# First attention of a two-layer cross-attention kernel: contiguous token tiles, row maxima turned by TensorE, key sums beside the value products

## The chip, the cores and the metric

The kernel runs on the 8 NeuronCores of one Trainium2 chip, one program on all of them, without traffic between cores. A core has TensorE (matmul; PE in the profile, its weight loads PEld), VectorE (DVE), ScalarE (ACT), GpSimd (POOL) and SyncE (SP, whose queue issues the DMAs). The metric is device time in microseconds of the slowest core. Before the change it is 896.93 us (median of 3 runs, 895.95 to 898.21).

## What is computed

Two layers, each a cross-attention and a feed-forward part, on x (2 x 512 x 1024) with a context (2 x 1024 x 1024). The change touches only the first attention. Cut to that:

```python
xn = rmsnorm(layernorm(x)) * ln_w
q = xn @ wq.T            # 32 heads of 32
k = ctx @ wk.T           #  8 key heads of 32, each used by 4 query heads
v = ctx @ wv.T
scores = q @ k.T / sqrt(32)              # 512 tokens x 1024 keys per head
out = softmax(scores, over keys) @ v
x = x + out @ wo.T
```

Then come the first feed-forward part (a base matrix and 8 LoRA experts, two chosen per token), the second attention (32 heads of 128) and the second feed-forward part. Everything is float32; where accuracy allows, a float32 product is made of three fp32r matmuls of high and low parts.

## The kernel before

Each core holds one batch of 512 tokens and works the first attention by **group** g of 8 (one key head, four query heads j). Per group two passes over the scores are made.

**Maxima.** For each head j, each of 4 token tiles t and each half of the keys, one matmul (`max_scores0`, L921; 32 items per group) puts a tile of scores, 128 tokens x 512 keys, into one of three PSUM banks, and VectorE takes the row maximum (`max0`, L1740). The stationary operand is the query tile. Token tile t holds tokens t, t+4, t+8, ..., so its weight load reads every fourth float of a row of `qp`. Item n may be written when the reduce of item n-3 is done.

**Joining.** When the 32 items of a group are reduced, `join_max0` (L1744 to L1755) takes the maximum of the two halves negated, once rounded to fp32r (high) and once in full, and subtracts: the low part. This is 128 partitions x 16 numbers each. It is called in `stream0` of VectorE after item k = 1 of the next group. `pack_max` (L621 to L626) on SP waits for it, stores both to DRAM (`max0s`), waits for the store, and loads them back as rows 96 and 97 of the queries `qp`, so that the second pass subtracts the maximum inside its matmul (98 rows instead of 96, the keys have ones there).

**Exponentials.** Per group 16 steps i = 4u + j (u: 256 keys, two chunks). A step issues two score matmuls (`scores0`, L956, transposed: 128 keys x 512 tokens), ScalarE exponentiates each (L1379) into one of twelve rooms `room0`, and between the two score matmuls go maxima items of later groups (`ahead0`: items 2i+12 and 2i+13, so that group g+1's last 20 items and group g+2's first 12 run in group g; in group 6 only steps 0 to 9 have any, in group 7 none). Score chunk n waits for the exponential of chunk n-3 (six banks instead of three near the end, `st_bank`).

**Value episodes and key sums.** At steps 3, 7, 11 and 15 TensorE multiplies 256 keys of exponentials with the values of the four heads (`pv0`, L977): 8 float32 matmuls with 32 output columns each, four side by side in the array (16 MATMUL records). The denominators come from a second kind, `pair_sums` (L995, also 16 records): GpSimd adds the exponentials of two u (`add_pair`, L1596, four adds of 128 x 1024 into `esum`, which is free again after the L995 that read it), and TensorE sums them against ones. They run at step `PAIR_AT` = 13 (pair 0 of this group) and step `LATE_AT` = 5 (pair 1 of the group before). An exponential of step i needs the room of twelve steps earlier, which pv0 and the pair add must have read. Then ScalarE copies the sums out (`sums0`), SP takes them through DRAM, VectorE inverts, GpSimd scales (`scale0`). Of the last group, VectorE adds pair 0 itself (L1794), and u = 2 and 3 are summed directly (L983).

The first 44 maxima items run earlier, one after every third matmul of the query projection (`early0`, groups 2 to 7 of it).

The order on every engine is the order of the program; SP's order is the loop at L670: pack_k and pack_q of group g+2, store_sums, load_sums, pack_max(g+1), store_inverses, load_inverses.

Of the kernel before, what the change touches and what calls it, by code (L numbers as in the profile page):

```python
# [25 lines left out]
P = 128  # L26
# [128 lines left out]
def block_program(nc, x_in, ctxT, w_kv0, w_kv1, wq0, wo0, lnw, wbase, bbase, a0, b0, wr0,  # L155
                  wq1, wo1, aw, bw, wr1, keysT, out):
    ctx = ExitStack()
    with ctx:
# [9 lines left out]
        sum0s = nc.dram_tensor("sum0s", [KV0, R0 * T], F32).ap()  # L168
        max0s = nc.dram_tensor("max0s", [KV0, 2 * R0, T], F32).ap()
        inv0s = nc.dram_tensor("inv0s", [KV0, R0 * T], F32).ap()  # L170
# [45 lines left out]
        nm0 = sb("nm0", [P, R0 * TT], F32)  # L216
        nmp = sb("nmp", [P, 2 * R0, TT], F32R)
        sum0 = sb("sum0", [P, R0 * T // P], F32)
# [48 lines left out]

        graw_x = x[:, 1, :]
        qtok = x[:, 2, :].rearrange("p (a n) -> p a n", a=2)
        rb1 = x[:, 3, 0:T]  # L270
# [7 lines left out]
        q_bank = lambda u: QB if u > 0 else TB1[0]  # L278
        SB0 = 0
        OB0, RB0 = 6, 7  # L280

# [42 lines left out]
        v1_landed = [sem(f"v1_landed{i}") for i in range(C1 // VG)]  # L324
        m_stored = sem("m_stored")
        m_packed = [sem(f"m_packed{i}") for i in range(2)]
        ones0_laid = sem("ones0_laid")
        ones_laid = sem("ones_laid")
        s0_ready = sem("s0_ready")
        mx0_done = sem("mx0_done")  # L330
        nm_hi = sem("nm_hi")
        nm_found = sem("nm_found")
# [124 lines left out]
        def ahead0(g, i):  # L457
            places = [2 * i + 12, 2 * i + 13]
            return [(g + 1 + k // NI0, k % NI0) for k in places if g + 1 + k // NI0 < KV0]

        EARLY0 = 4
# [58 lines left out]
        def _(sp):  # L520
# [100 lines left out]
            def pack_max(g):  # L621
                wait(nm_lo, g + 1)
                sp.dma_start(max0s[g].rearrange("k (n t) -> n k t", t=TT), nmp[:, :, :].bitcast(F32)).then_inc(m_stored, 16)
                wait(m_stored, (g + 1) * 16)
                sp.dma_start(qp[NK0:NK0 + 2, g % 3, :, :].rearrange("r j n -> r (j n)").bitcast(F32),
                             max0s[g].rearrange("(r j) n -> r (j n)", r=2)).then_inc(m_packed[g % 2], 16)  # L626

# [185 lines left out]
        def _(pe):  # L813
# [98 lines left out]
            def max_scores0(g, k):  # L912
                j, t, half = k // (2 * TT), k // 2 % TT, k % 2
                if t == 0 and half == 0:
                    pe.wait_ge(q_packed[g % 2][j], (g // 2 + 1) * 48)
                    if j == 0:
                        pe.wait_ge(k_packed[g % 2], (g // 2 + 1) * 48)
                        if g == 0:
                            wait_acc(A_Q0 + 2)
                pe.wait_ge(mx0_done, item0(g, k) + (2 if g * NI0 + k < NE0 + 2 else 1))  # L920
                pe.matmul(ps[:, item_bank(g, k), :], qp[0:NK0, g % 3, j, :].rearrange("p (n t) -> p t n", t=TT)[:, t, :],  # L921
                          kp[0:NK0, g % 3, half * 512:(half + 1) * 512], start=True, stop=True).then_inc(s0_ready, 1)

            def stream0(items):
                for g, k in items:
                    max_scores0(g, k)

            for g in range(KV0):
# [20 lines left out]
            def scores0(g, j, u, i):  # L949
                if j == 0 and u == 0 and i == 0:  # L950
                    pe.wait_ge(m_packed[g % 2], (g // 2 + 1) * 16)
                c, n = 2 * u + i, chunk0(g, j, u, i)
# [34 lines left out]
            def pair_sums(g, p):  # L987
                pe.wait_ge(pair_added, R0 * (pair0(g, p) + 1))
                if p == 0:
                    pe.wait_ge(ones0_laid, 1)  # L990
                    if g > 0:
# [7 lines left out]

            PAIR_AT, LATE_AT = 13, 5  # L1000

            wait_acc(A_Q0 + 6)
            for g in range(KV0):
                for i in range(GT):
# [4 lines left out]
                    scores0(g, j, u, 1)  # L1009
                    stream0(ahead[1:2])  # L1010
                    if j == R0 - 1 and (g > 0 or u > 0):
                        pv0(*((g, u - 1) if u > 0 else (g - 1, UT - 1)))
                    if g < KV0 - 1 and i == PAIR_AT:
                        pair_sums(g, 0)
                    if g > 0 and i == LATE_AT:
                        pair_sums(g - 1, 1)
                    if g == KV0 - 1 and i == PAIR_AT:
                        pair_sums(g, 0)
# [284 lines left out]
        def _(sc):  # L1303
# [96 lines left out]
            for g in range(KV0):  # L1400
                for i in range(GT):
# [3 lines left out]
                    if g > 0 and i == 4:  # L1405
                        out0(g - 1)
                    if g > 0 and i == 6:
                        sums0(g - 1)
# [230 lines left out]
        def _(v):  # L1639
# [103 lines left out]
            def join_max0(g):  # L1743
                v.wait_ge(mx0_done, item0(g, 2 * GT) + 3)  # L1744
                v.sem_inc(dve_steps, 1)
                halves = half0[:, g % 2, :, :, :].rearrange("p j t a -> p (j t) a")
                high = nmp[:, 0:R0, :].rearrange("p j t -> p (j t)")
                v.tensor_reduce(high, halves, X, ALU.max, negate=True).then_inc(nm_hi, 1)
                v.tensor_reduce(nm0[:, :], halves, X, ALU.max, negate=True).then_inc(nm_found, 1)
                v.wait_ge(nm_hi, g + 1)  # L1750
                v.sem_inc(dve_steps, 1)
                v.wait_ge(nm_found, g + 1)
                v.sem_inc(dve_steps, 1)
                v.tensor_tensor(nmp[:, R0:2 * R0, :].rearrange("p j t -> p (j t)").bitcast(F32), nm0[:, :], high.bitcast(F32),
                                ALU.subtract).then_inc(nm_lo, 1)  # L1755

# [3 lines left out]
            def stream0(items):  # L1760
                for g, k in items:
# [3 lines left out]
                    if k == 2 * GT - 1 and g == KV0 - 1:  # L1765
                        join_max0(g)

            for g in range(KV0):
# [269 lines left out]
```

## Time and profile before

| What | Value |
|---|---|
| Median of 3 runs | 896.93 us |
| The profiled execution | 897.49 us; span of its slowest core 895.7 us, cores 888.5 to 895.7 |
| PE busy, whole span | 859.0 us, 96% |
| DVE, ACT, POOL busy | 459.1, 433.5, 453.6 us |
| Granted TensorE clock | 0.992 (mean of the slowest core), 1.00 in every stretch from 0 to 400 us |
| Chain that ended last | PE 86%; lines 921, 956, 977 and 995 hold 8, 7, 6 and 3% |
| First attention, main loop | from 111.84 us (first score matmul) to 332.73 us (output product) |

A timeline row gives the start, the duration, engine, line, operation, tiles and count; rows of the same kind that follow each other are merged, and what stands in brackets is the idle time before and who ended it. Matmuls are pipelined, so their recorded durations overlap; distances between starts are what counts.

### The profile page before, as it was taken

The page shows a single profiled execution, that of the slowest core. Times are in us where ns is not written, and L with a number is a line of the kernel's source. Part 1 is how long each engine was busy: PE and PEld are TensorE (multiplying, and loading weights), DVE is VectorE, ACT ScalarE, POOL GpSimd, SP SyncE. Part 2 cuts the span into 40 slices and gives each one's busy share as a digit, 9 for nine tenths or more (in the row PEclk, how much of TensorE's full clock was granted, in tenths as well). Part 3 has the DMA queues.
Part 4 walks back from the last instruction along what each step waited for, and adds up shares of the span by engine and source line. Part 5 has one row for each costly group of instructions (what it writes and reads, how often), then busy time and mean ns, then how long its engine had stood idle before and what let it go on. Part 6 is the DMA issues. An engine that isn't in the chain of part 4 may idle for free.

```text
span 895.7 us, 11787 instructions; the slowest of 8 cores (888.5 to 895.7 us)
## 1 busy us (share of the span) xinstructions
PE 859.0 (96%) x4382; PEld 647.3 (72%) x4382; DVE 459.1 (51%) x694; ACT 433.5 (48%) x684; POOL 453.6 (51%) x215
## 2 busy tenths in 40 slices
PE   7999999999999999999999999976999999998987
PEld 6988865555555348888788888765788888887865
DVE  2446887777767336733305140253554555555653
ACT  3252176556665754314211151556476676664742
POOL 5744357676676804327243224537073573562645
PEclk9999999999999999999999999999899999999999
DMA  8665222211220035424521167598258558555352
GB/s 214 191 204 138 71 56 54 67 40 33 67 67 14 15 88 166 160 59 144 185 94 48 53 215 221 185 295 226 64 164 225 152 162 226 154 150 133 94 153 71
DMA packets 83353, 114.61 MB, mean 128 GB/s; under 512 B 20528, under 2 KB 42288, under 8 KB 83280
## 3 DMA queue, kind: packets, MB, share of 16 engines
q1 hardware_dynamic: 83296, 113.86, 44.2%
q8 instruction: 35, 0.57, 0.3%
q14 instruction: 22, 0.18, 0.1%
HBM read 92.58 MB, written 14.96 MB: 120 GB/s over the span
## 4 chain that ended last, share of the span: by engine, by line
PE 86%; DMA 4%; POOL 3%; ACT 2%; DVE 2%; SPq 2%; issue 1%; POOLq 0%; ACTq 0%; DVEq 0%
PE ps L816 18%; PE ps L818 18%; PE ps L817 18%; PE ps L921 8%; PE ps L956 7%; PE ps L977 6%; PE ps L945 4%; PE ps L995 3%; DMA x<-in_wq_dram 1%; DMA graw_more<-in_wq_dram 1%; POOL gl L1551 1%; PE ps L879 1%; POOL xl L1551 1%; DMA graw<-in_w_kv_dram 1%; SPq L587 1%
## 5 line engine op out<-in xcount | busy, mean ns | idle before, releaser
L1551 POOL TENSOR_TENSOR gl<-graw,gh 128x1024 fp32r<-128x1024 f32 (+1 forms) x81 | 167.9, 2074 | 287.6 <-ACT gh L1306 287.6
L1740 DVE TENSOR_REDUCE half<-ps 128x1 f32<-128x512 f32 x256 | 161.1, 683 | 55.6 <-PE ps L921 55.1
L1306 ACT ACTIVATE gh<-graw 128x1024 fp32r<-128x1024 f32 (+1 forms) x82 | 76.6, 935 | 197.1 <-PE ps L818 177.2
L1379 ACT ACTIVATE ex<-ps 128x512 f32<-128x512 f32 x176 | 92.3, 609 | 49.4 <-PE ps L956 49.1
L921 PE MATMUL ps<-kp,qp 96*128 96x512 f32 x256 | 109.3, 427 | 0.1
L956 PE MATMUL ps<-qp,kp 98*128 98x512 f32 x256 | 102.7, 421 | 0.6 <-ACT ex L1379 0.6
L1670 DVE TENSOR_TENSOR pl<-ps,ph 128x512 fp32r<-128x512 f32 x96 | 65.5, 686 | 71.8 <-ACT ph L1306 71.8
L1306 ACT ACTIVATE ph<-ps 128x512 fp32r<-128x512 f32 x96 | 57.3, 598 | 89.2 <-PE ps L945 89.1
L921 PEld LDWEIGHTS ps<-kp,qp 96*128 96x128 f32 x256 | 79.2, 310 | 17.5 <-DVE half L1740 5.9
L1873 DVE TENSOR_REDUCE nmax<-ps 128x1 f32<-128x1536 f32 x32 | 56.3, 1758 | 52.3 <-PE ps L818 52.3
L956 PEld LDWEIGHTS ps<-qp,kp 98*128 98x128 f32 x256 | 48.6, 192 | 42.3 <-issue 21.0
L945 PE MATMUL ps<-ident,e 128*128 128x128 f32 x384 | 57.4, 273 | 1.4 <-ACT e L1476 1.4
L945 PEld LDWEIGHTS ps<-ident,e 128*128 128x128 f32 x384 | 47.9, 141 | 14.1 <-issue 2.0
L1596 POOL TENSOR_TENSOR esum<-ex 128x1024 f32<-128x1024 f32 x20 | 47.1, 2384 | 17.1 <-PE ps L995 16.6
L1670 DVE TENSOR_TENSOR al<-act,ah 128x512 fp32r<-128x512 f32 (+1 forms) x18 | 25.7, 1430 | 51.0 <-ACT ah L1306 50.9
L1476 ACT ACTIVATE e<-ps,nmax 128x1536 f32<-128x1536 f32 x32 | 49.2, 1537 | 3.5 <-DVE nmax L1873 3.5
L1551 POOL TENSOR_TENSOR xl<-graw,xh 128x1024 fp32r<-128x1024 f32 x11 | 26.4, 2398 | 45.5 <-ACT xh L1306 45.5
L816 PE MATMUL ps<-gh,xh 128*128 128x512 f32 x120 | 47.6, 397 | 0.9 <-POOL gl L1551 0.9
L818 PE MATMUL ps<-gh,xl 128*128 128x512 f32 x120 | 46.8, 390 | 0.0
L817 PE MATMUL ps<-gl,xh 128*128 128x512 f32 x120 | 46.8, 390 | 0.0
L1596 POOL TENSOR_TENSOR esum<-more,ex 128x1024 f32<-128x1024 f32 x15 | 35.4, 2384 | 21.4 <-PE ps L995 21.4
L816 PE MATMUL ps<-ch,gh 128*128 128x512 f32 x96 | 38.1, 396 | 6.5 <-DVE cl L1652 6.5
(253 smaller groups left out, 1993.0 us busy)
## 6 DMA issues: line engine op xcount, KB each, us to landing
graw<-in_wq_dram SPq DMA_DIRECT2D x24, 512.0 KB, 4.6
graw<-in_wo_dram SPq DMA_DIRECT2D x24, 512.0 KB, 4.5
craw<-in_ctxT_dram SPq DMA_DIRECT2D x15, 512.0 KB, 4.6
graw<-in_w_kv_dram SPq DMA_DIRECT2D x24, 256.0 KB, 2.7
qp<-qh SPq DMA_DIRECT2D x64, 64.0 KB, 2.0
graw<-in_wbase_dram SPq DMA_DIRECT2D x8, 512.0 KB, 3.3
graw<-in_w_kv_dram SPq DMA_DIRECT2D x8, 512.0 KB, 4.5
x<-in_wq_dram SPq DMA_DIRECT2D x8, 512.0 KB, 4.4
```

What stands on the lines that cost most here:

```text
L816: pe.matmul(o, wh, mh, start=start, stop=False, skip_group_check=not check)
L817: pe.matmul(o, wh, ml, start=False, stop=False, skip_group_check=not check)
L818: return pe.matmul(o, wl, mh, start=False, stop=stop, skip_group_check=not check)
L921: pe.matmul(ps[:, item_bank(g, k), :], qp[0:NK0, g % 3, j, :].rearrange("p (n t) -> p t n", t=TT)[:, t, :], kp[0:NK0, g % 3, half * 512:(h ...
L945: tr = pe.transpose(ps[:, bank, t * P:(t + 1) * P], e[:, t, c * P:(c + 1) * P], ident[:, :])
L956: pe.matmul(ps[:, st_bank(n), :], kp[0:NK0 + 2, g % 3, c * P:(c + 1) * P], qp[0:NK0 + 2, g % 3, j, :], start=True, stop=True).then_inc(st_ ...
L1306: return sc.activation(o, i, ACT.Copy, scale=scale)
L1379: sc.activation(room0(g, j, u)[:, i * T:(i + 1) * T], ps[:, st_bank(c), :], ACT.Exp).then_inc(exp0_done, 1)
L1551: return po.tensor_tensor(o, i, h.bitcast(F32), ALU.subtract)
L1596: po.tensor_tensor(esum[:, j, :], room0(g, j, 2 * p), room0(g, j, 2 * p + 1), ALU.add).then_inc(pair_added, 1)
L1670: return v.tensor_tensor(o, i, h.bitcast(F32), ALU.subtract)
L1740: v.tensor_reduce(half0[:, g % 2, j, t, half:half + 1], ps[:, item_bank(g, k), :], X, ALU.max).then_inc(mx0_done, 1)
```

## The change

- Token tile t now holds tokens 128t to 128t+127. The weight load of L921 reads 128 neighbouring floats.
- `join_max0` makes only the full negated maximum `nm0` (128 x 16).
- New on TensorE, `turn_max0`: one transpose of `nm0` against the identity, to 16 partitions x 128, into bank 7 (the key sums' bank; bank 3 for group 0). It stands at step 12 (`TURN_AT`) after the second maxima item, for group 0 in the early stage after item (1, 5).
- New on VectorE, `split_max0`: copy from PSUM to the high part (16 x 128), wait, subtract to the low part. It follows item k = 5 (`TURN0`) of the next group, where before the whole join followed k = 1. The join stays there.
- `pack_max` is two DMAs from SBUF to row 96 and row 97 of `qp`; the pass through DRAM and the wait in between go.
- `PAIR_AT` goes from 13 to 15 and `LATE_AT` from 5 to 7, so that key sums follow directly on a pv0 (the last group keeps 13). ScalarE's `sums0` moves from step 6 to step 8. The first key sums of a group also wait for the split, which reads the same bank.

```diff
-        nmp = sb("nmp", [P, 2 * R0, TT], F32R)
+        nmr = [gh_more[0:R0 * TT, i * P:(i + 1) * P] for i in range(2)]
+        NM_BANK0 = 3
+        nm_bank = lambda g: NM_BANK0 if g == 0 else RB0
+        TURN0, TURN_AT = 5, 12
             def pack_max(g):
                 wait(nm_lo, g + 1)
-                sp.dma_start(max0s[g].rearrange("k (n t) -> n k t", t=TT), nmp[:, :, :].bitcast(F32)).then_inc(m_stored, 16)
-                wait(m_stored, (g + 1) * 16)
-                sp.dma_start(qp[NK0:NK0 + 2, g % 3, :, :].rearrange("r j n -> r (j n)").bitcast(F32),
-                             max0s[g].rearrange("(r j) n -> r (j n)", r=2)).then_inc(m_packed[g % 2], 16)
+                for r in range(2):
+                    sp.dma_start(qp[NK0 + r:NK0 + r + 1, g % 3, :, :].rearrange("r j (t n) -> r (j t) n", n=P).bitcast(F32),
+                                 nmr[r].bitcast(F32)).then_inc(m_packed[g % 2], 16)
@@ max_scores0
-                pe.matmul(ps[:, item_bank(g, k), :], qp[0:NK0, g % 3, j, :].rearrange("p (n t) -> p t n", t=TT)[:, t, :],
+                pe.matmul(ps[:, item_bank(g, k), :], qp[0:NK0, g % 3, j, t * P:(t + 1) * P],
                           kp[0:NK0, g % 3, half * 512:(half + 1) * 512], start=True, stop=True).then_inc(s0_ready, 1)
@@ stream0 of TensorE
+                    if (g, k) == (1, TURN0):
+                        turn_max0(0)
+            def turn_max0(g):
+                if g == 0:
+                    wait_acc(A_Q0 + 1 + NM_BANK0)
+                pe.wait_ge(nm_found, g + 1)
+                pe.transpose(ps[0:R0 * TT, nm_bank(g), 0:P], nm0[:, :], ident[:, :]).then_inc(nm_turned, 1)
@@ scores0
-                    pe.wait_ge(m_packed[g % 2], (g // 2 + 1) * 16)
+                    pe.wait_ge(m_packed[g % 2], (g // 2 + 1) * 32)
@@ pair_sums
+                if p == 0:
+                    pe.wait_ge(nm_lo, min(g + 2, KV0))
-            PAIR_AT, LATE_AT = 13, 5
+            PAIR_AT, LATE_AT = 15, 7
@@ main loop of TensorE, after stream0(ahead[1:2])
+                    if i == TURN_AT and g + 1 < KV0:
+                        if g > 0:
+                            pe.wait_ge(row0_out, g)
+                        turn_max0(g + 1)
-                    if g == KV0 - 1 and i == PAIR_AT:
+                    if g == KV0 - 1 and i == 13:
                         pair_sums(g, 0)
@@ main loop of ScalarE
-                    if g > 0 and i == 6:
+                    if g > 0 and i == 8:
                         sums0(g - 1)
@@ join_max0, VectorE
-                high = nmp[:, 0:R0, :].rearrange("p j t -> p (j t)")
-                v.tensor_reduce(high, halves, X, ALU.max, negate=True).then_inc(nm_hi, 1)
                 v.tensor_reduce(nm0[:, :], halves, X, ALU.max, negate=True).then_inc(nm_found, 1)
+            def split_max0(g):
+                rows = ps[0:R0 * TT, nm_bank(g), 0:P]
+                if g > 0:
+                    v.wait_ge(m_packed[(g - 1) % 2], ((g - 1) // 2 + 1) * 32)
+                v.wait_ge(nm_turned, g + 1)
+                v.tensor_copy(nmr[0], rows).then_inc(nm_hi, 1)
                 v.wait_ge(nm_hi, g + 1)
                 v.sem_inc(dve_steps, 1)
-                v.wait_ge(nm_found, g + 1)
-                v.sem_inc(dve_steps, 1)
-                v.tensor_tensor(nmp[:, R0:2 * R0, :].rearrange("p j t -> p (j t)").bitcast(F32), nm0[:, :], high.bitcast(F32),
-                                ALU.subtract).then_inc(nm_lo, 1)
+                v.tensor_tensor(nmr[1], rows, nmr[0].bitcast(F32), ALU.subtract).then_inc(nm_lo, 1)
@@ stream0 of VectorE
                     if k == 2 * GT - 1 and g == KV0 - 1:
                         join_max0(g)
+                        split_max0(g)
+                    if k == TURN0 and g > 0:
+                        split_max0(g - 1)
```

## Rows read from the trace of the kernel before

**Rows 1.** Timeline, group 3: a stretch of 16 matmuls; start, duration, engine, line.

```profile
208.82 0.50 PE L956 MATMUL ps<-qp,kp 98*128 98x512 f32 x1
...
209.59 3.68 DVE L1740 TENSOR_REDUCE half<-ps 128x1 f32<-128x512 f32 x6 [1.45 <-PE ps L921]
...
212.73 0.31 PEld L921 LDWEIGHTS ps<-kp,qp 96*128 96x128 f32 x1 [0.18 <-DVE half L1740]
...
213.28 1.92 PE L977 MATMUL ps<-ex,v 128*32 128x512 f32 x16
```

**Rows 2.** Timeline, just behind: a stretch of 8, key sums, the next stretch.

```profile
215.13 0.50 PE L956 MATMUL ps<-qp,kp 98*128 98x512 f32 x1
...
217.21 1.92 PE L995 MATMUL ps<-esum,ones 128*32 128x512 f32 x16
...
219.07 0.50 PE L956 MATMUL ps<-qp,kp 98*128 98x512 f32 x1
```

**Rows 3.** Timeline, end of the loop: two sets of narrow matmuls in direct succession.

```profile
325.73 1.92 PE L977 MATMUL ps<-ex,v 128*32 128x512 f32 x16
...
327.47 1.90 PE L983 MATMUL ps<-ex,ones 128*32 128x512 f32 x16
```

**Rows 4.** Page, costliest groups: line, engine, shapes, count, busy us, mean ns, idle.

```profile
L921 PEld LDWEIGHTS ps<-kp,qp 96*128 96x128 f32 x256 | 79.2, 310 | 17.5 <-DVE half L1740 5.9
```

**Rows 5.** Timeline, group 7: a weight load behind a wait, then a narrow set.

```profile
308.40 0.19 PEld L956 LDWEIGHTS ps<-qp,kp 98*128 98x128 f32 x1 [0.30 <-ACT ex L1379]
...
308.83 0.16 PEld L977 LDWEIGHTS ps<-ex,v 128*32 128x32 f32 x8 [0.25 <-ACT ex L1379]
```

**Rows 6.** Timeline, PE in the early stage: two maxima items, 16 matmuls apart.

```profile
84.43 0.40 PE L921 MATMUL ps<-kp,qp 96*128 96x512 f32 x1
...
88.20 0.39 PE L921 MATMUL ps<-kp,qp 96*128 96x512 f32 x1
```

**Rows 7.** Timeline, PE in the output product: 12 matmuls apart.

```profile
349.90 0.39 PE L816 MATMUL ps<-gh,ah 128*128 128x512 f32 x1
...
352.62 0.39 PE L816 MATMUL ps<-gh,ah 128*128 128x512 f32 x1
```

**Rows 8.** Timeline, DVE: the end of the first join in the main loop.

```profile
128.13 0.18 DVE L1749 TENSOR_REDUCE nm<-half 128x16 f32<-128x32 f32 x1
...
128.47 0.18 DVE L1754 TENSOR_TENSOR nmp<-nm,nmp 128x16 f32<-128x16 f32 x1 [0.17 <-DVE nm L1749]
```

**Rows 9.** Groups of instructions with shapes kept apart, DVE, whole span.

```profile
L1754 DVE TENSOR_TENSOR nmp<-nm,nmp 128x16 f32<-128x16 f32 x8 | 7.2, 904 | 1.3 <-DVE nm L1749 1.3
...
L1964 DVE COPY q16T<-ps 48x128 f32<-48x128 f32 x1 | 0.3, 282 | 0.8 <-PE ps L1266 0.8
```

**Rows 10.** Timeline, PE: four transposes of 128 x 128 among wide matmuls.

```profile
437.15 0.60 PE L1081 MATMUL ps<-ident,gwide 128*128 128x128 f32 x4
...
437.82 0.39 PE L817 MATMUL ps<-gl,xh 128*128 128x512 f32 x1
```

**Rows 11.** DMA issues, 60 to 330 us: count, KB each, median us to landing.

```profile
qp<-qh SPq DMA_DIRECT2D x64, 64.0 KB, 2.0
...
max0s<-nmp SPq DMA_DIRECT2D x8, 16.0 KB, 3.5
```

**Rows 12.** Timeline, end of group 6: score stretches without maxima.

```profile
299.46 0.96 PE L956 MATMUL ps<-qp,kp 98*128 98x512 f32 x3
...
301.16 1.92 PE L995 MATMUL ps<-esum,ones 128*32 128x512 f32 x16
...
303.30 7.07 POOL L1596 TENSOR_TENSOR esum<-more,ex 128x1024 f32<-128x1024 f32 x3 [3.60 <-PE ps L995]
...
303.63 2.07 ACT L1379 ACTIVATE ex<-ps 128x512 f32<-128x512 f32 x4 [1.48 <-PE ps L956]
```

**Rows 13.** Timeline, group 7: its first stretch and its late key sums.

```profile
306.64 1.46 PEld L956 LDWEIGHTS ps<-qp,kp 98*128 98x128 f32 x7 [0.92 <-DMA qp<-max0s]
306.64 2.26 PE L956 MATMUL ps<-qp,kp 98*128 98x512 f32 x8
...
312.74 1.92 PE L995 MATMUL ps<-esum,ones 128*32 128x512 f32 x16 [0.87 <-POOL esum L1596]
```

More of the change, by code:

```diff
@@ L168, in block_program @@
         sum0s = nc.dram_tensor("sum0s", [KV0, R0 * T], F32).ap()
-        max0s = nc.dram_tensor("max0s", [KV0, 2 * R0, T], F32).ap()
         inv0s = nc.dram_tensor("inv0s", [KV0, R0 * T], F32).ap()
@@ L216, in block_program @@
         nm0 = sb("nm0", [P, R0 * TT], F32)
-        nmp = sb("nmp", [P, 2 * R0, TT], F32R)
+        to_align = sb("to_align", [P, 2 * R0, TT], F32)
         sum0 = sb("sum0", [P, R0 * T // P], F32)
@@ L324, in block_program @@
         v1_landed = [sem(f"v1_landed{i}") for i in range(C1 // VG)]
-        m_stored = sem("m_stored")
         m_packed = [sem(f"m_packed{i}") for i in range(2)]
@@ L330, in block_program @@
         mx0_done = sem("mx0_done")
+        nm_turned = sem("nm_turned")
         nm_hi = sem("nm_hi")
```

## The prediction

> **What bounds the kernel now.** I read the page first: PE is busy 96% of the span, the others about half, and the chain that ended last is 86% PE. Then the stretches of 20 us over the first attention: PE fills each from 111.84 to 300 us, at a granted clock of 1.00. So the question is what the time between two PE starts consists of, and for that the timeline is the view. The main loop is strikingly regular: wide matmuls (L956 and L921 in turn) in stretches of 8 or 16, and between them sets of narrow ones (L977 or L995).
>
> A stretch of 8 takes 2.08 us from its first start to the set behind it (217.21 - 215.13), a set with the way back to wide matmuls 1.86 us (219.07 - 217.21) [rows 2]. Eight more matmuls at the pace of 0.236 us [rows 6] would make 3.97 us of a stretch of 16. It takes 4.46 us (213.28 - 208.82) [rows 1]: 0.49 us is a stall, and the rows show whose. VectorE starts its first reduce 0.77 us into the stretch and does six in 3.68 us, with one lasting 0.68 us, so a new one every 0.60. PE makes a maxima item every 0.47 us. There are three banks, so the eighth item waits for the fifth reduce, which ends at 0.77 + 4 x 0.60 + 0.68 = 3.85; the eighth weight load begins at 3.91 (212.73). In stretches of 8, with four items, VectorE never gets in the way. The 13 stretches of this kind from 123 to 298 us are alike within 0.02 us, except the last, where maxima run out.
>
> A full group (1 to 5) is thus 4 x 2.08 + 2 x 4.46 + 6 x 1.86 = 28.4 us, all on the path.
>
> **The change, part by part.**
>
> Moving the key sums. L995 from step 13 to 15 and from 5 to 7 joins two sets. The second of two sets in succession costs 1.74 us (327.47 - 325.73) [rows 3] in place of 1.86, and the two stretches of 8 at its sides become one of 16: the seam saved is 2 x 2.08 + 2 x 1.86 = 7.88 against an unstalled 3.97 + 3.60 = 7.57. But a stretch of 16 has the VectorE stall: 4.46 + 3.60 = 8.06. So this step alone **costs** 0.18 us each time instead of gaining 0.31.
>
> Contiguous weight loads. L921's load takes 310 ns [rows 4], a contiguous one of about the same size 190 ns [rows 5]. Where is that on the path? Behind a VectorE wait the load is exposed: from load start to the next set 0.55 us with L921 (212.73 to 213.28) [rows 1], 0.43 us with L956 (308.40 to 308.83) [rows 5]. So every stalled stretch of 16 loses 0.12 us and takes 4.34. Where PE runs freely the load lies under the matmul before it. There the pace is the same 0.236 us when every fourth matmul is an L921 (88.20 - 84.43 over 16) [rows 6] as when every second is. Products without L921 go at 0.227 us (2.72 over 12) [rows 7]. The 9 ns between them do not grow with the share of strided loads, and I put them down to the waits that these streams carry, not to the stride: no gain.
>
> The Trainium skill speaks for a larger gain: its page Advanced Engine Details and Errata, section Memory Cachelines, says that SBUF reads which touch a new 16-byte line with each access pay a penalty, and a step of four floats is that. The load's own 310 against 190 ns agrees; what it would give the path is the second rival below.
>
> The turn. One transpose of 16 columns. Four transposes and one wide matmul take 0.67 us (437.82 - 437.15) [rows 10], so four cost 0.44 and one between 0.1 and 0.44, more if 16 columns count as another shape of the array (0.3, the seam above). In the main loop it lies in the stretch of steps 12 to 15, which VectorE stretches beyond it: nothing. For group 0 it lies bare in the query projection: I take 0.35 us. Its waits are met: nm_found dates from step 10, row0_out from step 8.
>
> The split. VectorE copies 128 elements out of PSUM (282 ns for such a copy) [rows 9], waits 0.16 us for itself (128.31 to 128.47) [rows 8], and subtracts 128 (the like again); with the overlap of neighbours that is about 0.65 us. Its place matters more than its size: the old join fell behind the sixth item of a stretch, after the fifth reduce on which the eighth item waits, and so cost nothing. The split stands behind the second item of the stretch of steps 12 to 15 and pushes the fifth reduce. That stretch becomes 4.34 + 0.65 = 4.99 us, and 3.97 us of PE work plus the turn stays below it. A gain is excluded, since nothing leaves this stretch for it; its upper bound is the old subtraction, 904 ns on average and up to 1.92 us beside GpSimd [rows 9]. I stay near the low end since it now reads PSUM. What is queued behind it are the next reduces, and PE behind them.
>
> The DRAM pass. Two DMAs from SBUF (2.0 us for a larger copy of this kind) replace 3.5 us and a load [rows 11]. The result is wanted at the first score of the next group. The split ends 2.65 us into the stretch, the DMAs land some 3 us later, and 4.99 + 3.60 us pass until they are needed: hidden, as it was (only group 7 shows a wait, 0.92 us where 0.84 is usual) [rows 13]. SP loses a 3.5 us wait ahead of store_inverses; those still wait for VectorE at step 15.
>
> A full group then is 4 x 4.34 + 0.65 + 2 x 1.86 + 2 x 3.60 = 28.93, **+0.53 us**; five of them +2.65. Group 0 has only the second merge: 4.99 + 3.60 - 7.88 = +0.71, less 0.12 for each of two other stalled stretches: +0.47. Group 6: one stretch -0.12, the first merge 4.34 + 3.60 - 7.88 = +0.06, and at steps 12 to 15 only scores, four of which take 1.70 us (301.16 - 299.46) behind ScalarE, which does one in 0.49 us (2.07 for four) [rows 12]. Eight take 1.70 + 4 x 0.49 = 3.66, so 7.26 against 7.12: about 0 in all with the wait of group 7 gone.
>
> Group 7 is where the moved key sums meet GpSimd. The four adds of pair 1 of group 6 cannot start before L995 of its pair 0 has freed `esum`; they now start 2.1 us after L995's start at step 13 (303.30 - 301.16) [rows 12], take 9.43 us (7.07 for three), and L995 waits for them even now (0.87 us at 312.74) [rows 13]. Without maxima PE is fast here (eight scores in 308.83 - 306.64 = 2.19 us) [rows 5, 13]: 2.19 + 1.86 + 2.19 + 1.74 = 7.98 us after the group's start it reaches step 7's key sums. The adds begin when the group does, at 0.23, and end at 9.66. Now: 6.10 us to L995, 1.86, four scores 1.14, 1.86 = 10.96 us until step 8. Then: 9.66 + 1.86 = 11.5. **+0.6 us**, where without the adds it would be -1.1. In the full groups the same adds have 14 us and stay hidden.
>
> Sum: 0.35 + 0.47 + 2.65 + 0 + 0.6 = **+4.1 us**. The profiled execution took 897.5, so 901.6 by its own clock; it lies 0.6 above the median, and I forecast **901.0 us** against 896.93.
>
> **The rivals.** A, the forecast: VectorE paces all stretches of 16. 899.5 to 903.
>
> B, the stride sets the pace. If contiguous loads bring 0.227 us, the early stage (44 items in 176 matmuls) gains 1.5 us, and the first reduce of each stretch may start up to 0.12 earlier, 24 stretches, 2.9 at most. That gives 896.6 to 899.5, say 898. For it: the two paces [rows 6, 7]. Against: the pace ignores how many loads are strided. The skill's cacheline sentence belongs here.
>
> C, the split is held by GpSimd as the subtraction was: 904 - 177 = 0.73 us more in six stretches, +4.4, 905.4. For it: the spread of L1754 [rows 9]. Against: copies from PSUM show no such spread.
>
> D, faster: the stall is not VectorE's pace but the exposed load behind each wait. With 0.19 us loads PE would keep up, stretches of 16 fall to 3.97, and a group to 4 x 3.97 + 10.92 = 26.8, 1.6 less; with six such groups and the price of the turn some 8 us: 889. It decides if more than 2 of the 4.1 us vanish this way, that is if a stalled stretch falls under 4.2. Against it: six reduces follow each other without a gap [rows 1], so VectorE is full.
>
> **How the numbers follow.** A 0.50, B 0.27, C 0.13, D 0.10. The range 895.5 to 905.5 takes A, B and most of C, and leaves D out. 0.3% (2.7 us, about what a measurement of this kernel can tell from no change) puts the borders at 894.2 and 899.6. Slower: nearly all of A and C less what A's low edge loses, 0.58; same: B and that edge, 0.31; faster: D and a little, 0.11.
>
> **What would show it.** Stretches of 16 at 4.3 us everywhere, about 5.0 at steps 12 to 15; sets of 3.6; the load of L921 at 0.19; pace 0.235 in the early stage; in group 7 a wait of L995 for POOL of 1.7 us; no wait for qp. It would be wrong if free stretches ran at 0.227, if the split lasted over 1 us, or if the double sets cost more than 3.6.

## The result and the profile after

The changed kernel took 901.68 us (median of 20 executions). Against the kernel before in the same comparison (897.17 us) the ratio is 1.004 (95% interval 1.0028 to 1.0051), so it is 0.4% slower. Four of the 20 executions, and one of the kernel before, fell in a slower state with a lower granted clock on some cores; the ratio leaves them out, and the other 16 have a median of 901.1 us. The forecast was 901.0 us, and slower the likeliest sign. The profiled execution took 899.7 us (before 897.49). One pair of executions is weak evidence on the whole, since the slowest cores differ. The main loop is not: from the first to the last score matmul it takes 213.2 to 213.5 us on every core before and **217.9 to 218.0 after, +4.4**. I read the rest from that.

The page, costliest groups (line, engine, shapes, count, busy us, mean ns, idle and its releasers). L926 and L1761 are what L921 and L1740 were:

```profile
L926 PEld LDWEIGHTS ps<-kp,qp 96*128 96x128 f32 x256 | 48.2, 188 | 27.7 <-DVE half L1761 17.0
L1761 DVE TENSOR_REDUCE half<-ps 128x1 f32<-128x512 f32 x256 | 160.4, 682 | 62.7 <-PE ps L926 62.5
```

The load fell from 310 to 188 ns [rows 4], 31 us of weight loading in all. On the path little of it shows (run 1 below).

The timeline of a full group on core 0 (start, duration, engine, line, the idle time before and who ended it), PE first, then VectorE in the stretch of steps 12 to 15:

```profile
196.96 0.50 PE L971 MATMUL ps<-qp,kp 98*128 98x512 f32 x1
...
203.16 0.50 PE L971 MATMUL ps<-qp,kp 98*128 98x512 f32 x1
...
207.54 1.05 PE L992 MATMUL ps<-ex,v 128*32 128x512 f32 x6
...
217.35 0.50 PE L971 MATMUL ps<-qp,kp 98*128 98x512 f32 x1
...
222.29 0.63 PE L992 MATMUL ps<-more,v 128*32 128x512 f32 x3
...
225.86 0.50 PE L971 MATMUL ps<-qp,kp 98*128 98x512 f32 x1
```

```profile
218.12 1.29 DVE L1761 TENSOR_REDUCE half<-ps 128x1 f32<-128x512 f32 x2 [1.27 <-PE ps L926]
219.33 0.27 DVE L1775 CAST gh_more<-ps 16x128 fp32r<-16x128 f32 x1
219.74 0.28 DVE L1778 TENSOR_TENSOR gh_more<-ps,gh_more 16x128 fp32r<-16x128 f32 x1
219.95 3.65 DVE L1761 TENSOR_REDUCE half<-ps 128x1 f32<-128x512 f32 x6
```

A stretch of 16 takes 4.38 us (207.54 - 203.16; 4.46 in [rows 1]), the one of steps 12 to 15 4.94 (222.29 - 217.35), two sets in succession 3.57 (225.86 - 222.29). The group is 225.86 - 196.96 = 28.90 us, where 28.40 stood before. Between the reductions lie 0.62 us of split (219.95 - 219.33), and with them the stretch is longer by 0.56.

Not in the sum of the prediction is group 6, ScalarE's copy of the key sums (L1419), now in a stretch whose maxima run out (ScalarE first, then PE):

```profile
299.42 0.59 ACT L1419 COPY row<-ps 128x512 f32<-128x512 f32 x1
299.89 2.10 ACT L1400 ACTIVATE more<-ps 128x512 f32<-128x512 f32 x4
```

```profile
300.57 1.48 PE L971 MATMUL ps<-qp,kp 98*128 98x512 f32 x3 [0.36 <-ACT more L1400]
301.98 1.92 PE L992 MATMUL ps<-ex,v 128*32 128x512 f32 x16
```

PE waits for exponentials queued behind that copy; the stretch takes 4.15 us where the last one before took 3.65. Group 7, PE and then GpSimd:

```profile
311.06 2.26 PE L971 MATMUL ps<-qp,kp 98*128 98x512 f32 x8
...
320.80 1.92 PE L1012 MATMUL ps<-esum,ones 128*32 128x512 f32 x16 [1.49 <-POOL esum L1617]
322.66 0.73 PE L971 MATMUL ps<-qp,kp 98*128 98x512 f32 x2
```

```profile
311.35 7.10 POOL L1617 TENSOR_TENSOR esum<-more,ex 128x1024 f32<-128x1024 f32 x3 [3.85 <-PE ps L1012]
318.40 2.35 POOL L1617 TENSOR_TENSOR esum<-last,ex 128x1024 f32<-128x1024 f32 x1
```

The adds end at 320.75 and the key sums start there. Step 8 comes 11.60 us after the group's start (10.96 before).

By group, from one first score matmul to the next: group 0 +0.4 (26.3 us), groups 1 to 5 +2.8 (144.8 against 5 x 28.40), group 6 +0.50 (27.38 against 26.88), group 7 to the output product +0.66 (26.75 against 26.09). That is the 4.4. The times before are those of core 7, which the rows ahead of the prediction show; those after are of core 0.

The early stage went the other way. From its first maxima item to its last it took 40.42 us before and 40.23 us after, with the turn of group 0 in it (core 0 of both): 0.19 us less.

### The profile page after: what moved, and what is told of

Its sections match the earlier page's. It is cut to its first block, busy times and chain, and to the rows that moved or that the text cites. A ratio compares the mean times of both kernels' runs of the same rounds, so it can differ in the third digit from the quotient of the medians.

```text
span 897.9 us, 11808 instructions; the slowest of 8 cores (890.9 to 897.9 us)
## 1 busy us (share of the span) xinstructions
PE 858.2 (96%) x4390; PEld 628.7 (70%) x4390; DVE 452.8 (50%) x694; ACT 432.2 (48%) x684; POOL 453.0 (50%) x215
## 4 chain that ended last, share of the span: by engine, by line
PE 84%; ACT 4%; DVE 3%; POOL 3%; DMA 3%; issue 2%; SPq 1%; POOLq 0%; ACTq 0%; DVEq 0%
PE ps L821 19%; PE ps L823 19%; PE ps L822 19%; PE ps L992 6%; PE ps L971 5%; PE ps L926 5%; PE ps L960 4%; PE ps L1012 3%; DVE half L1761 1%; ACT ex L1400 1%; DMA x<-in_wq_dram 1%; DMA graw_more<-in_wq_dram 1%; PE ps L884 1%; POOL xl L1572 1%; POOL esum L1617 1%
## 5 line engine op out<-in xcount | busy, mean ns | idle before, releaser
L1761 DVE TENSOR_REDUCE half<-ps 128x1 f32<-128x512 f32 x256 | 160.4, 682 | 62.7 <-PE ps L926 62.5
L926 PE MATMUL ps<-kp,qp 96*128 96x512 f32 x256 | 107.6, 420 | 2.3 <-DVE half L1761 2.2
L926 PEld LDWEIGHTS ps<-kp,qp 96*128 96x128 f32 x256 | 48.2, 188 | 27.7 <-DVE half L1761 17.0
L822 PE MATMUL ps<-gl,xh 128*128 128x512 f32 x120 | 46.8, 390 | 0.0
```

What stands on the lines that cost most here:

```text
L822: pe.matmul(o, wh, ml, start=False, stop=False, skip_group_check=not check)
L926: pe.matmul(ps[:, item_bank(g, k), :], qp[0:NK0, g % 3, j, t * P:(t + 1) * P], kp[0:NK0, g % 3, half * 512:(half + 1) * 512], start=True, ...
L1761: v.tensor_reduce(half0[:, g % 2, j, t, half:half + 1], ps[:, item_bank(g, k), :], X, ALU.max).then_inc(mx0_done, 1)
```

## The experiments

The theory: VectorE's rate paces every stretch of 16, the split adds itself to one stretch per group, and the key sums where they now stand cost more than the sets in succession save. The rivals: the stride sets PE's pace; GpSimd holds up the split. Each kernel below was compared with the kernel before on the same chip. The loop is that of core 0, unless a range is given; the changed kernel's is 217.9 us.

**1. The stride back, all else as changed.**

```diff
-                pe.matmul(ps[:, item_bank(g, k), :], qp[0:NK0, g % 3, j, t * P:(t + 1) * P],
+                pe.matmul(ps[:, item_bank(g, k), :], qp[0:NK0, g % 3, j, :].rearrange("p (n t) -> p t n", t=TT)[:, t, :],
```

> The changed kernel with the weight loads of the maxima items strided by four floats again (the layout no longer fits the query order, so row maxima land at the wrong tokens: part of the softmax's guard is wrong, the amount of work is the same). Measure: the main loop from the first to the last score matmul, 217.9 us in the changed kernel on every core, 213.5 before. Theory (VectorE paces every stretch of 16 wide matmuls, and the load matters only where it is exposed behind VectorE's wait): stalled stretches go from 4.34 back to 4.46 us, 25 of them, so the loop grows by 3.0 us to 220.9 and the time by the same; the early stage goes from 0.233 to 0.235 us per matmul, 0.3 us. Rival (the stride sets the pace of wide matmuls): stretches of 16 fall behind by up to 16 x 9 ns = 0.14 us more each, loop 224 or more, early stage 1.5 us longer. Rival (the DRAM pass or the turn cost the time): no change here.

Loop 220.4 us; ratio 1.0069 (1.0047 to 1.009). The load of its page:

```profile
L926 PEld LDWEIGHTS ps<-kp,qp 96*128 96x128 f32 x256 | 79.4, 310 | 21.5 <-DVE half L1761 10.4
```

Its stretches take 4.46 and 5.07, the changed kernel's 4.35 and 4.95. So contiguous loads bring 0.12 us a stretch, 2.5 us in the loop, all of it behind waits. The early stage's pace is 0.2344 to 0.235 us here and 0.233 in the changed kernel; 0.227 did not come. The second rival falls.

**2. The moved key sums alone, on the kernel before.**

```diff
-            PAIR_AT, LATE_AT = 13, 5
+            PAIR_AT, LATE_AT = 15, 7
...
-                    if g == KV0 - 1 and i == PAIR_AT:
+                    if g == KV0 - 1 and i == 13:
...
-                    if g > 0 and i == 6:
+                    if g > 0 and i == 8:
```

> The kernel before with one part of the change: key sums at steps 15 and 7 instead of 13 and 5 and ScalarE's copy of the sums at step 8, nothing else. Theory: each of 12 merged places costs 0.18 us (a stretch of 16 at 4.46 and a set of 3.60 against 7.88), group 6 loses 0.14 and 0.5 us to ScalarE (its copy now falls into a stretch that ScalarE paces), group 7 loses 0.6 us to GpSimd's late adds. Loop 213.5 + 3.4 = 216.9 us, time near 900.6. Rival (a saved seam is a gain, and the loss of the change comes from turn and split): 12 x 0.31 us less, loop 209.8, time near 893.5.

The expectation missed by far: ratio 1.0322 (1.0284 to 1.0361), 929.7 us, and a loop of 235 to 246 us. Core 7, VectorE, then GpSimd, then PE:

```profile
164.12 4.89 DVE L1754 TENSOR_TENSOR nmp<-nm,nmp 128x16 f32<-128x16 f32 x1 [0.17 <-DVE nm L1749]
168.94 2.47 DVE L1740 TENSOR_REDUCE half<-ps 128x1 f32<-128x512 f32 x4
```

```profile
159.60 7.08 POOL L1596 TENSOR_TENSOR esum<-ex,more 128x1024 f32<-128x1024 f32 x3 [4.92 <-PE ps L995]
166.65 2.33 POOL L1596 TENSOR_TENSOR esum<-ex,last 128x1024 f32<-128x1024 f32 x1
```

```profile
169.67 0.62 PE L921 MATMUL ps<-kp,qp 96*128 96x512 f32 x1 [3.06 <-DVE half L1740]
```

A subtraction of 16 numbers in each partition lasts 4.89 us and ends (169.01) when GpSimd's four adds do (168.98). In the kernel before it took 0.90 us on average [rows 9]: with the key sums at step 13 the adds start earlier, and are nearly over when the join comes. Of the 40 subtractions of groups 2 to 6 on the eight cores, 34 took 4.85 to 4.90 us and passed the end of two adds like this one; six ended after 0.20 to 0.25 us, with the add then running. PE then idles 3.06 us, and what follows is the granted clock (the time windows of PE: stretch, busy, clock, DMA share):

```profile
165.00:170.00 5.00, 1.94 (x12) 1.00 0.02 3
170.00:175.30 5.30, 5.30 (x17) 0.55 0.11 6
175.30:180.00 4.70, 4.70 (x34) 0.79 0.20 39
```

0.55 is close to the lower of the clock's two levels, 1.2 of 2.4 GHz, for most of a stretch; a pair of wide matmuls takes 0.85 us there in place of 0.47. One wait thus costs more than its own length. The two parts of the change are not independent: the old subtraction, all in SBUF, makes the move of the key sums dear. Run 3 puts that condition back into the changed kernel.

**3. The subtraction's operands in SBUF, all else as changed.**

```diff
-                v.tensor_tensor(nmr[1], rows, nmr[0].bitcast(F32), ALU.subtract).then_inc(nm_lo, 1)
+                v.tensor_tensor(nmr[1], nmr[0].bitcast(F32), nmr[0].bitcast(F32), ALU.subtract).then_inc(nm_lo, 1)
```

> The changed kernel, with the subtraction of the split reading its high part twice from SBUF (its result is zero, so the low part of the maxima is left out) instead of the maxima in PSUM. Theory: in the kernel with the old turn and the key sums moved, the subtraction with both operands and its result in SBUF took 4.89 us and ended when GpSimd's run of four additions did; if it is the SBUF operands that GpSimd holds up, the subtraction here takes over 1 us in most groups, up to the end of GpSimd's run, and the stretch of steps 12 to 15 grows from 4.95 to 6.3 us or more: the time 5 to 12 us above that of the changed kernel. Rival: it was held by its shape or its place in the old turn; then the subtraction stays near 0.28 us and the time at that of the changed kernel.

Ratio 1.0144 (1.0116 to 1.0173), loop 227.1. All instructions of the line in this kernel (min/median/max), then in the changed kernel:

```profile
L1778 DVE TENSOR_TENSOR gh_more<-gh_more x8: 280/1200/2428, 107.9 to 314.6; 16x128 fp32r<-16x128 f32 x8
```

```profile
L1778 DVE TENSOR_TENSOR gh_more<-ps,gh_more x8: 278/278/279, 108.1 to 305.2; 16x128 fp32r<-16x128 f32 x8
```

One of them beside GpSimd, VectorE first:

```profile
161.86 1.20 DVE L1778 TENSOR_TENSOR gh_more<-gh_more 16x128 fp32r<-16x128 f32 x1
```

```profile
155.86 4.72 POOL L1617 TENSOR_TENSOR esum<-ex,more 128x1024 f32<-128x1024 f32 x2
160.53 2.39 POOL L1617 TENSOR_TENSOR esum<-ex,last 128x1024 f32<-128x1024 f32 x1
```

The last add ends at 162.92, the subtraction at 163.06. One operand in PSUM is what keeps the split at 0.28 us: all eight lie within 1 ns, and six of them fall beside running adds. The third rival falls for this kernel, and its mechanism is real.

It would have cost 9.2 us in the loop (227.1 against 217.9) and not the 4.4 that the prediction gave it, since the clock falls too: on core 0 PE waits 1.30 to 1.32 us for VectorE in four of five full groups, and behind three of these waits the granted clock is 0.66 or 0.67 over the next 5 us (16 narrow matmuls in 3.53 us instead of 1.92 behind the one at 163.72).

The Trainium skill, page Advanced Engine Details and Errata, section VectorE Performance Modes, says that VectorE's second SBUF port is shared with GpSimd and that instructions using it block each other; these rows agree. The one held ends with an add and does not run at a reduced rate beside it; with which add differs. Here it is the one that runs. In run 2 it was mostly the last of the four, past the end of two others, but at the join of group 7 it was on every core the one that ran (core 0; two more adds follow):

```profile
320.97 1.19 DVE L1754 TENSOR_TENSOR nmp<-nm,nmp 128x16 f32<-128x16 f32 x1 [0.17 <-DVE nm L1749]
```

```profile
317.39 9.40 POOL L1596 TENSOR_TENSOR esum<-ex 128x1024 f32<-128x1024 f32 x4 [3.66 <-PE ps L995]
```

Why it passes some ends and takes others stays open.

**4. Key sums in their old places.** With them `sums0` goes back to step 6, the turn stands ahead of step 12's scores, and the split two items earlier, ahead of that stretch's reductions. Contiguous loads and the new turn stay.

```diff
-            PAIR_AT, LATE_AT = 15, 7
+            PAIR_AT, LATE_AT = 13, 5
...
-                    if k == TURN0 and g > 0:
+                    if k == (TURN0 if g == 1 else 3) and g > 0:
```

> The changed kernel with the key sums back at steps 13 and 5 (ScalarE's copy at 6), contiguous loads and turn kept. So that the sums of step 13 need not wait for the bank, the turn stands ahead of step 12's scores and the split follows item k = 3, in VectorE's idle time beside the value products. Theory: stretches of 8 stay at 2.08 us, stretches of 16 take 4.34, the split hides, group 7 as before: loop 213.5 - 0.24 - 5 x 0.24 - 0.12 = 211.9 us, time about 1.5 us under the kernel before. Rival (turn and split cost wherever they stand): 0.6 us per group more, loop 215.5. Rival (the stride never mattered): loop 213.5.

Loop 212.1 to 212.3 over the cores, ratio 0.9983 (0.996 to 1.0006): 1.3 us less than before in the loop. A full group takes 28.18 us. What made the changed kernel slower is thus where the key sums and the split stand, not the new way of turning.

**5. Reductions over half the columns.**

```diff
-                v.tensor_reduce(half0[:, g % 2, j, t, half:half + 1], ps[:, item_bank(g, k), :], X, ALU.max).then_inc(mx0_done, 1)
+                v.tensor_reduce(half0[:, g % 2, j, t, half:half + 1], ps[:, item_bank(g, k), 0:256], X, ALU.max).then_inc(mx0_done, 1)
```

> The changed kernel with VectorE's reduce of each maxima item over 256 of its 512 columns (half of the keys are left out of the maximum; everything else is computed). A reduce then takes some 0.42 us instead of 0.68, under PE's 0.47 per item. Theory (VectorE's pace is the stall): stretches of 16 fall from 4.34 to 3.97 us, that of steps 12 to 15 from 4.95 to about 4.1, the first 16 pairs of the loop from 10 to 8 us, unless ScalarE (0.49 us per chunk) is next; loop 203 to 206 us. Rival (exposed loads or PE's own rate): loop stays at 217 to 218.

Each maximum leaves half of its columns out. Loop 208.9 (one execution, 893.57 us; the kernel before had a median of 899.8 on that chip). In the full groups, stretches without a ScalarE copy fall to 3.93 to 3.97 us (one on each core has 4.17), those of steps 12 to 15 to 4.03 to 4.10, but those with a copy stay at 4.37 to 4.39 (one at 4.67). VectorE was the pace, as the theory has it; in the stretches with a copy the weight load of the next score matmul now waits for ScalarE's exponentials (up to 0.6 us), so the gain was less than expected.

**6. The split after the ninth item instead of the sixth, for all groups from the second on.**

```diff
-                    if k == TURN0 and g > 0:
+                    if k == (TURN0 if g == 1 else 8) and g > 0:
```

> The changed kernel with VectorE's split (copy and subtraction of the turned maxima) put after the ninth item of the next group instead of at TURN0, for the second group on; nothing else. If the 0.55 us by which the stretch of steps 12 to 15 is longer than the other stretches of 16 matmuls (4.95 against 4.38 to 4.40) is the split in VectorE's path, that stretch falls to about 4.37 and the split's 0.6 us lies in a stretch of 8 matmuls, where VectorE has slack: 0.6 less in five or six groups, the loop 217.9 -> 214.6 to 214.9 us, the time about 3 us below that of the changed kernel. Rival: the rows of maxima then come to the queries too late, TensorE waits at the first score matmul of a group, and the gain is given back there. Second rival: the stretch is long for the turn on TensorE, and stays at 4.95.

Ratio 1.0025 (1.0011 to 1.004), loop 215.4 (214.7 to 217.2 over the cores). The stretch of steps 12 to 15 falls from 4.95 to 4.34 in every full group, which is the theory, and a full group without a wait takes 28.30. The rival took part of it back twice, by 0.43 us at the start of group 6 and more at the start of group 2:

```profile
167.44 0.50 PE L971 MATMUL ps<-qp,kp 98*128 98x512 f32 x1 [0.61 <-DMA qp<-gh_more]
```

All groups have the same time to spare there. The two DMAs mostly land in 1.8 us, but in 3.4 at worst on this core. They are issued from 163.41 on, the second about half a microsecond behind the first, and the group could start at 166.83: 3.4 us for both are then too few. All cores lose 0.4 to 1.4 us in waits for this DMA; the changed kernel none.

**7. Also ScalarE's copies one step earlier, and group 6's first key sums back at step 13.**

```diff
-                    if g < KV0 - 1 and i == PAIR_AT:
+                    if g < KV0 - 1 and i == (PAIR_AT if g < KV0 - 2 else 13):
...
-                    if g > 0 and i == 4:
+                    if g > 0 and i == 3:
...
-                    if g > 0 and i == 8:
+                    if g > 0 and i == 7:
```

> As late_split, and ScalarE's two extra copies (the outputs, the row sums) one step earlier, the last group's first key sums at step 13 as in the kernel before. What should go, beside late_split's 3 us: the stretch of 4.15 us in the last group but one (0.5, ScalarE's copy of the row sums in a stretch without maxima), one stretch of 4.66 (0.3), and TensorE's wait of 1.49 us for GpSimd's sums in the last group. The loop about 212.3 us, the time 2 to 2.5 us below that of late_split. Rival: ScalarE's copies cost the same 0.3 to 0.5 wherever they stand, and only the 1.5 us of the last group goes: the loop about 213.2.

No gain: ratio 1.0026 (1.0011 to 1.0041), loop 216.6 (214.3 to 218.9); 212.3 was expected. The copies did as expected (all stretches 4.34, group 6's 3.67 for 4.15). The key sums did not; PE, then GpSimd:

```profile
303.85 3.47 PE L1012 MATMUL ps<-esum,ones 128*32 128x512 f32 x16 [2.41 <-POOL esum L1617]
```

```profile
294.44 9.36 POOL L1617 TENSOR_TENSOR esum<-ex 128x1024 f32<-128x1024 f32 x4 [3.99 <-PE ps L1012]
```

The adds of a pair can start only after the key sums of the pair before, now at step 7, and take 9.4 us; at step 13 they are not done. The wait of group 7 moved to group 6 and grew, and the 16 narrow matmuls behind it took 3.47 us instead of 1.92, at a granted clock of 0.55 (303.8 to 307.4). The waits of run 6 for the DMA are there too, on six of eight cores.

**8. As 7, the maxima matmul first in each step.**

```diff
-                    scores0(g, j, u, 0)
                     stream0(ahead[0:1])
-                    scores0(g, j, u, 1)
+                    scores0(g, j, u, 0)
                     stream0(ahead[1:2])
+                    scores0(g, j, u, 1)
```

> As placed, and in each step of the loop the matmul of maxima goes ahead of the score matmul instead of behind it. Theory: a stretch of 16 takes 4.34 us and not 16 x 0.235 = 3.8 since VectorE's eight reductions of about 0.5 us start only one matmul and its drain after the stretch does, and TensorE waits for their banks at the end; then VectorE starts about 0.3 us earlier, a stretch takes about 4.0, and the loop falls to 204 to 206 us, the time to 887 to 889. Rival: the eight reductions and ScalarE's exponentials (0.49 each) set the pace by themselves, whatever comes first: the stretch stays at 4.3 and the time at that of placed.

Ratio 1.0011 (0.9996 to 1.0026), loop 215.0 to 217.8 where 204 to 206 was expected: the stretches stay at 4.33 to 4.35. VectorE did start earlier:

```profile
201.13 0.50 PE L926 MATMUL ps<-kp,qp 96*128 96x512 f32 x1
...
205.15 0.40 PE L971 MATMUL ps<-qp,kp 98*128 98x512 f32 x1
205.48 1.93 PE L992 MATMUL ps<-ex,v 128*32 128x512 f32 x16
```

My reasoning had the error, not the machine: VectorE's pace fixes the time from the first to the last maxima matmul, some 3.7 us. A score matmul stood ahead of the first; now one stands behind the last, and the stretch is as long. This kernel also has the wait of run 7, and its windows show the clock behind it:

```profile
290.00:300.00 10.00, 10.00 (x63) 1.00 0.02 3
300.00:310.00 10.00, 7.63 (x28) 0.62 0.11 29
```

**9. A maxima matmul at both ends of each stretch.** Split and copies as found above, key sums where the change put them.

```diff
+                    early = i % 4 < 2
+                    if early:
+                        stream0(ahead[0:1])
                     scores0(g, j, u, 0)
-                    stream0(ahead[0:1])
+                    if not early:
+                        stream0(ahead[0:1])
...
-                    if k == TURN0 and g > 0:
+                    if k == (TURN0 if g == 1 else 6 if g == 2 else 8) and g > 0:
```

> The changed kernel with four edits: the split late in VectorE's queue (after the ninth item, in the third group after the seventh, so that the rows reach the queries in time), ScalarE's copies after steps 3 and 7, and in the first two steps of every stretch of four the matmul of maxima ahead of the score matmul, in the last two behind it. Theory: between the first and the last of a stretch's eight maxima matmuls lie 3.7 us, set by VectorE's reductions at 0.61; the kernel with the maxima first in every step kept 4.34 us since a score matmul moved from before the first to behind the last. With a maxima matmul at both ends the stretch takes 3.7 + 0.33 = 4.0 us, in some 28 stretches 0.33 less: the loop about 206 us. Rival: ScalarE is next, eight exponentials of 0.49 and a copy of 0.49 in two stretches of each group: half of the stretches stay at 4.3 to 4.4, the loop 208.5 to 209.5, the time 5 us below that of the kernel before. Third: TensorE keeps 4.34 for a cause that is not VectorE's pace.

**894.99 us, ratio 0.9968 (0.9949 to 0.9987): 0.3% faster than the kernel before**, and below the changed kernel too, whose own ratio lies at 1.0028 to 1.0051. Loop 209.2 (209.0 to 209.7), 8.7 less than the changed kernel's and 4.3 less than before. PE, then VectorE:

```profile
200.98 0.50 PE L926 MATMUL ps<-kp,qp 96*128 96x512 f32 x1
...
204.78 0.39 PE L926 MATMUL ps<-kp,qp 96*128 96x512 f32 x1
205.10 1.92 PE L992 MATMUL ps<-ex,v 128*32 128x512 f32 x16
```

```profile
201.52 4.88 DVE L1768 TENSOR_REDUCE half<-ps 128x1 f32<-128x512 f32 x8 [1.11 <-PE ps L926]
```

3.80 us lie between the first and the last maxima matmul, 4.12 in the stretch; 4.0 was expected. The loop came out as the rival had it, but the rival's sign, copy stretches apart from the others, is not there: of the first three stretches in each full group all but one (4.41) stand at 4.11 to 4.14, the fourth with the turn at 4.18 to 4.22. The one stretch where I had put the split two items earlier, against the wait of run 6, takes 4.71 and loses 0.5 us; it was the wrong group for that wait. The wait itself stayed away on seven of eight cores, which a faster loop does not explain; the DMA landed within 2.2 us on core 0 here.

**10. The same order, key sums in their old places.** Run 4 with the order of run 9, by steps 0, 1, 4, 6, 8, 9, 12 and 14.

```diff
+                    early = i in (0, 1, 4, 6, 8, 9, 12, 14)
+                    if early:
+                        stream0(ahead[0:1])
                     scores0(g, j, u, 0)
...
```

> The kernel with the key sums back in their own places (a loop of 212.2 us), with a matmul of maxima at both ends of every stretch between two sets of narrow matmuls, as in the run beside it. Here the copies of ScalarE lie in the short stretches. Theory: the two stretches of 16 in each group go from 4.34 to 4.0, the short ones of 8 (2.08) lose nothing, as VectorE isn't behind there: 0.33 x 14 = 4.6 us, the loop 207.6 us, the time about 6 us below that of the kernel before. Rival: the stretches stay as they are, and the loop at 212.2.

Loop 211.7, ratio 0.9988 (0.9974 to 1.0003); 207.6 was expected. The stretches of 16 fall to 4.12, but those of 8 rise from 2.07 to 2.17, and the net is 0.5 us. That 0.1 us also fits run 9's 4.12 for 4.0; its cause stays open.

Runs 9 and 10 beside each other answer what moving the key sums is worth. Where VectorE stalls the stretches, the old places are no worse (full group 28.18 us in run 4, 28.30 in run 6). Where it stalls them less, the moved ones win, 27.41 against 28.07 us per full group, since one stretch of 16 (4.12) is shorter than two of 8 (4.34) and one seam goes (a seam is the change from wide matmuls to narrow ones and back).

## Why the prediction was right, and where its steps missed

- **VectorE paces the stretches of 16, the load adds 0.12 us behind a wait.** Forecast 4.34, measured 4.34 to 4.39; shown from both sides by runs 1 (4.46) and 5 (3.92 to 3.97). The rival with 3.97 us through loads alone fell: the loads are at 188 ns and the stall is there.
- **Moving the key sums costs 0.18 us each time.** For two sets 3.60 was taken, 3.57 came. But the step reads "this step alone", and alone it cost 21.5 to 32.7 us in the loop (run 2), as it moves GpSimd's adds onto the old join's subtraction. The prediction priced it by PE's seams alone. In the change as a whole that cost can't arise, so the sum did not suffer; the sentence was wrong.
- **The split adds 0.65 us to the stretch of steps 12 to 15.** Forecast 4.99, measured 4.94 to 4.95; 0.62 us of VectorE. That reading PSUM keeps it low was a choice near the lower end and is now shown (run 3).
- **The turn.** Free in the loop, as said. In the early stage I took 0.35 us; three wide matmuls at 0.233 and the turn stand in this sequence:

```profile
106.64 0.39 PE L926 MATMUL ps<-kp,qp 96*128 96x512 f32 x1
106.87 0.27 PE L941 MATMUL ps<-ident,nm 128*16 128x128 f32 x1
106.90 0.47 PE L821 MATMUL ps<-xh,gh 128*128 128x512 f32 x1
107.21 0.39 PE L822 MATMUL ps<-xl,gh 128*128 128x512 f32 x1
```

  From L926 to L822 0.57 us where two paces make 0.47: the turn costs 0.10, the lower bound. Sixteen columns are no seam of the kind that 32 are.
- **Pace of free stretches.** 0.235 forecast, 0.233 came, so contiguous loads gave 2 ns a matmul, not the 9 of the rival. The prediction took no gain here; over the 172 matmuls between the first and the last maxima item of the early stage it is 0.3 us. With the turn's 0.10 the stage became 0.19 us shorter where +0.35 was forecast.
- **Pass through DRAM hidden.** No wait for `qp` in the loop, and the two DMAs land in 1.8 us (median). Run 6 shows the margin: with a split three items later the rows come late at the start of two groups.
- **Full groups +0.53.** Measured +0.50, and +2.8 for five (forecast 2.65), as one stretch took 4.66 behind ScalarE's copy.
- **Group 6 at 0: the step that failed.** It came out at +0.50. The sum followed PE, VectorE and GpSimd through that group, but not `sums0`, which the change moves on ScalarE's queue from step 6 to step 8. There, maxima run out, ScalarE sets the pace, and the 0.47 us of the copy (299.89 - 299.42) lie on the path. The prediction itself had found ScalarE to pace the stretch behind it. Run 7 confirms: a step earlier, 3.67 for 4.15.
- **Group 7 at +0.6.** Measured +0.64 to step 8, by the mechanism named; the wait for GpSimd is 1.49 us where 1.7 was forecast.

The sum was 4.1 us, the traces give 4.4 - 0.2 = 4.2, and the ratio's 0.4% are 3.6 (2.5 to 4.6). That the sum came so near is in part luck: the 0.50 us missing for group 6 was made up by the 0.54 too much in the early stage. The terms of the full groups and of group 7 came out by the mechanisms named. What made slower the likeliest forecast was counting the split and the merged stretches against VectorE's rate instead of against PE's work.

## What to carry to other kernels

Where two engines hand buffers to each other, find which one's rate spans the stretch, and put its first item at the start and its last at the end: what stands outside this span adds to it. When a step is moved, walk through every queue it is in, also those of engines with much idle time; both steps that failed here, one copy of 0.47 us and one small subtraction, were on such queues. Before two parts of a change are judged apart, ask whether one is the condition of the other, as the turn out of PSUM is here for the moved sums.

## What the runs showed of the hardware

- A VectorE subtraction with all operands in SBUF, begun beside GpSimd's adds of about 2.4 us, ended with an add: 1.19 to 4.89 us for 128 x 16 elements, 0.25 where it began just before an add's end (run 2), up to 2.43 for 16 x 128 (run 3). The 4.89 us pass the end of two adds. With one operand in PSUM it took 278 or 279 ns beside the same adds.
- After a PE wait of 3.06 us the granted clock stood at 0.55 over the next 5.3 us (run 2), and in the 10 us around the wait for GpSimd at step 13 it was 0.62 (run 8). In the changed kernel's loop, with a wait of 1.49 us, it stayed at 1.00, but behind waits of 1.30 and 1.32 us in run 3 it fell to 0.66 (over 5 us) in some groups and stayed at 1.00 in others. The length of one wait alone does not decide it.
- A weight load with a step of four floats lasts 310 ns and one of neighbouring floats 188, and PE's pace in free stretches changes by 2 ns (0.235 to 0.233).
